# Cross-attentions with folded projections, and a last talking-heads unit searched from below

## The edit

A new helper, `Context`, prepares the context side of a cross-attention. The values of each head are multiplied by that head's rows of the output weights (`fold_values`), so that the turned probabilities, once normalised, give the output directly; query-independent. For the wide attention the keys are also multiplied by the query weights (`fold_keys`), so the scores come from the normalised tokens without queries; this part, and the making and masking of its values, now stands inside the FAVOR attention. A cross-attention normalises the probabilities before they are turned: on GpSimd, for the last half tile on VectorE. Turns have 5 pieces of 128 everywhere (before: 8 of 77 in the wide attention). In FAVOR, V is made token by token without a copy and turn, and the masked features' weights by one VectorE instruction where GpSimd had 16.

In the talking heads, the groups of the last unit that have fewer than 120 scores are kept with their sign changed and searched from below, in (width - 64) // 8 + 1 rounds instead of 8 (2, 3, 4, 5, 6, 7 for six groups; the last two keep 8); a `min` over the row replaces the first maximum for the exponential. For the last two groups, choosing and weights are VectorE's (before: GpSimd's); the last copy is shared by ScalarE and VectorE, and the last projection follows in halves. The warming products in the last rounds of the program are taken out.

The diff, cut to its core:

```diff
+class Context:
...
+    def fold_keys(self, pe, i, bank, KM):
+        if i == 0:
+            pe.wait_ge(self.k_masked, 2)
+        c, _ = self.pieces["wq"]
+        for j in range(3 * i, min(3 * i + 3, self.nj)):
+            ins = pe.matmul(bank(i)[:, j % 3 * 2 * SC:(j % 3 + 1) * 2 * SC], self.w[:, c + j * P:c + (j + 1) * P],
+                            KM[:, 2 * j:2 * j + 2, :].rearrange("p a s -> p (a s)"), start=True, stop=True)
+        ins.then_inc(self.k_folded, 1)
+    def keep_keys(self, act, i, bank):
+        n = min(6, NH - 6 * i)
+        act.wait_ge(self.k_folded, i + 1)
+        act.activation(self.K[:, 6 * i:6 * i + n, :].rearrange("p h s -> p (h s)"), bank(i)[:, 0:n * SC], ACT.Copy).then_inc(self.k_kept, 1)
+    def fold_values(self, pe, i, bank):
+        if i == 0 and not self.wide:
+            pe.wait_ge(self.v_masked, 2)
+            pe.wait_ge(self.v_cleared, 1)
+        c, _ = self.pieces["wo"]
+        for x in range(4 * i, min(4 * i + 4, 2 * NCHUNK)):
+            half, part = divmod(x, NCHUNK)
+            out = bank(i)[:, x % 4 * P:(x % 4 + 1) * P]
+            if self.wide:
+                pairs = [j for j in range(4) if 2 * SC * j < P * (part + 1) and 2 * SC * (j + 1) > P * part]
+                for j in pairs:
+                    at, y = STRIP[j] + P * part - 2 * SC * j, c + (4 * half + j) * P
+                    ins = pe.matmul(out, self.VM[:, half, at:at + P], self.w[:, y:y + P], start=(j == pairs[0]), stop=(j == pairs[-1]))
+            else:
+                ins = pe.matmul(out, self.VM[:, half, P * part:P * (part + 1)], self.w[:, c:c + P], start=True, stop=True)
+        ins.then_inc(self.v_folded, 1)
+    def keep_values(self, act, i, bank):
+        n = min(4, 2 * NCHUNK - 4 * i)
+        act.wait_ge(self.v_folded, i + 1)
+        act.activation(self.VW.rearrange("p a c n -> p (a c) n")[:, 4 * i:4 * i + n, :].rearrange("p c n -> p (c n)"),
+                       bank(i)[:, 0:n * P], ACT.Copy).then_inc(self.v_kept, 1)
...

+                def scores(u):
+                    t, half = divmod(u, 2)
+                    if not wide and u < 2:
+                        pe.wait_ge(q_kept, 1)
+                        pe.wait_ge(context.k_masked, u + 1)
+                    if u >= 2:
+                        pe.wait_ge(shifted, u - 1)
+                    for g in range(2):
+                        h0 = half * HU + g * G
+                        ins = pe.matmul(ps_s[:, 2 * (u % 2) + g, 0:G * SC], (xnT if wide else QT)[:, t * P:(t + 1) * P],
+                                        context.K[:, h0:h0 + G, :].rearrange("p h s -> p (h s)"), start=True, stop=True)
+                    ins.then_inc(scored, 1)
...
+                def weigh(u):
+                    t, half = divmod(u, 2)
+                    if u < NU - 1:
+                        pe.wait_ge(kept, 2 * u + 2)
+                    else:
+                        pe.wait_ge(kept, 2 * u + 1)
+                        pe.wait_ge(last_kept, 1)
+                    if u == 0:
+                        pe.wait_ge(context.v_kept, 3)
+                    if half == 0 and t >= 2:
+                        pe.wait_ge(added, t - 1)
+                    out = ps_o[:, t % 2, 0:D]
+                    for c in range(NCHUNK):
+                        ins = pe.matmul(out, PTs[:, u % 3, c, :], context.VW[:, half, c, :], start=(half == 0 and c == 0), stop=False)
+                    ins.then_inc(weighed, 1)
+                    if half:
+                        pe.matmul(out, core.ones[:, :], core.row(rows["bo"]), start=False, stop=True).then_inc(out_made, 1)
                 if not wide:
...
-                        pe.matmul(result, core.ones[:, :], core.row(rows["bo"]), start=False, stop=True).then_inc(out_made, 1)
+                    context.keys(pe, bank_k)
+                    context.values(pe, bank_v)
+                    c, _ = pieces["wq"]
+                    pe.matmul(ps_s[:, 2, 0:nt * P], st.w[:, c:c + P], xnT[:, 0:nt * P], start=True, stop=True).then_inc(q_made, 1)
+                for r in range(NU + LAG_WEIGH):
+                    if r < NU:
+                        scores(r)
+                    if r == 1:
+                        for i in range(3):
+                            context.fold_values(pe, i, bank_vw)
+                    if 0 <= r - LAG_WEIGH:
+                        weigh(r - LAG_WEIGH)
+                    if 0 <= r - LAG_TURN < NU:
+                        turn(r - LAG_TURN)
                 ahead.tensor(pe, next_bank, ps_o[:, 0, 0:P], (0, 0))
...

+                def maxima(u):
+                    dve.wait_ge(scored, u + 1)
+                    dve.tensor_reduce(top(u), bank_s(u), AX, ALU.max).then_inc(topped, 1)
+                def shift(u):
+                    dve.wait_ge(topped, u + 1)
+                    if u >= 2:
+                        dve.wait_ge(exped, u - 1)
+                    dve.tensor_tensor(sc[:, u % 2].rearrange("p (g h) s -> p g h s", g=2), bank_s(u),
+                                      top(u).unsqueeze(3).to_broadcast([P, 2, G, SC]), ALU.subtract).then_inc(shifted, 1)
+                def sums(u):
+                    dve.wait_ge(exped, u + 1)
+                    chain.done(dve.tensor_reduce(den[:, u, :], by_head(u), AX, ALU.add))
+                    chain.wait()
+                    dve.reciprocal(rden[:, u, :], den[:, u, :]).then_inc(summed, 1)
+                def residual(t):
...
+                        context.mask_keys(dve, half, bank_k, context.K)
+                    for half in range(2):
+                        context.mask_values(dve, half, bank_v)
+                for r in range(NU + LAG_ADD - 1):
+                    if r >= LAG_ADD and (r - LAG_ADD) % 2 == 0:
+                        residual((r - LAG_ADD) // 2)
+                    if r < NU:
+                        maxima(r)
+                    if 1 <= r <= NU:
+                        sums(r - 1)
+                    if r == NU:
+                        dve.wait_ge(summed, NU)
+                        normalise(dve, NU - 1, last_normed)
+                    if r < NU:
+                        shift(r)
+                    if r == NU + 1:
+                        u = NU - 1
                         dve.wait_ge(turned, 2 * u + 2)
                         if u >= 3:
-                            dve.wait_ge(weighted, u - 2)
+                            dve.wait_ge(weighed, u - 2)
                         n = len(PARTS[1])
-                        dve.tensor_copy(PTs[:, u % 3, NCH - n:NCH, :].rearrange("p h s -> p (h s)"),
-                                        ps_t[0:CW, use_no["turn", u, 1] % NB, 0:n * P]).then_inc(kept_v, 1)
-                        if wide:
-                            dve.tensor_reduce(den[:, u, :], probabilities(u), AX, ALU.add).then_inc(summed, 1)
-                    u = r - LAG_WEIGH
-                    if 0 <= u < NU:
-                        if wide:
-                            dve.wait_ge(summed, u + 1)
-                            chain.done(dve.reciprocal(rden[:, u, :], den[:, u, :]))
-                            dve.wait_ge(weighted, u + 1)
-                        else:
-                            dve.wait_ge(weighted, u + 1)
-                            chain.done(dve.reciprocal(rden[:, u, :], outputs(u)[:, :, dh]))
-                        chain.wait()
-                        if u >= 4:
-                            dve.wait_ge(o_turned, u - 3 if wide else (u - 4) // 2 + 1)
-                        dve.tensor_tensor(O[:, u % 4, :].rearrange("p (h d) -> p h d", h=HU),
-                                          outputs(u)[:, :, 0:dh],
-                                          rden[:, u, :].unsqueeze(2).to_broadcast([P, HU, dh]), ALU.mult).then_inc(o_ready, 1)
+                        dve.tensor_copy(PTs[:, u % 3, PARTS[1][0]:NCHUNK, :].rearrange("p c s -> p (c s)"),
+                                        ps_t[:, 1, 0:n * P]).then_inc(last_kept, 1)
...

                         turn(t + 2)
+                    if t == 0:
+                        context.keys(pe, context_k)
+                    if t == 2:
+                        context.values(pe, context_v)
                 pe.wait_ge(o_ready, NT)
                 for t in range(NT):
                     ins = pe.transpose(ps_t[:, t * P:(t + 1) * P], O[:, t, :], ident)
                 ins.then_inc(o_turned, 1)
+                for i in range(2):
+                    context.fold_keys(pe, i, context_f, KM)
                 pe.wait_ge(oT_ready, 1)
                 for t in range(NT):
                     pe.matmul(bank_out(t), OT[:, t * P:(t + 1) * P], st.piece("wo"), start=True, stop=False)
                     pe.matmul(bank_out(t), core.ones[:, :], core.row("a1_bo"), start=False, stop=True).then_inc(out_made, 1)
-                ahead.tensor(pe, next_bank, ps_n[:, 0:P], (0, 0))
+                pe.wait_ge(context.v_masked, 2)
+                context.fold_keys(pe, 2, context_f, KM)
+                pe.wait_ge(context.k_kept, 3)
```

(102 more changed lines are left out.)

464 lines of the change are left out of this document (217 added, 247 removed).

## The computation

```python
# cross-attention of layer 1 (wide; those of layers 0, 2 and 3 have dh = 8, biases, no gate)
xn = _layernorm(x, ln_gamma, ln_beta)
q = (xn @ w_q).reshape(B, SQ, NUM_HEADS, DIM_HEAD)
k, v = jnp.split(context @ w_kv, 2, axis=-1)          # then split into heads
scores = jnp.einsum('bqhd,bkhd->bhqk', q * SCALE, k)
attn = jax.nn.softmax(scores, axis=-1)
out = jnp.einsum('bhqk,bkhd->bqhd', attn, v).reshape(B, SQ, INNER)
return (out @ w_out + b_out) * jnp.tanh(gate[0])

# talking heads of layer 2: 64 memory keys before the 128 of a block, causal
dots = jnp.einsum('bhij,hk->bkij', jnp.einsum('bhid,bhjd->bhij', q, k) * SCALE, pre_proj)
dots = jnp.where(causal[None, None], mask_value, dots)
kth = jax.lax.top_k(dots, 64)[0][..., -1:]
attn = jax.nn.softmax(jnp.where(dots < kth, mask_value, dots), axis=-1)
attn = jnp.einsum('bhij,hk->bkij', attn, post_proj)
out = jnp.einsum('bhij,bhjd->bhid', attn, v)           # then joined, @ Wout.T + bout
```

## The kernel as it stood

| what | value |
|---|---|
| time, median of 3 | 1055.18 us (1055.09 to 1058.34) |
| profiled execution: its time, its span | 1055.07 us, 1053.3 us |
| cross-attention of layer 0, first product | 93.4 us |
| FAVOR attention, first product; its first feature product | 183.6 us; 191.9 us |
| wide cross-attention, first product to last addition | 229.2 to 295.4 us |
| last maximum of the talking heads, last addition | 789.2 us, 806.4 us |
| cross-attention of layer 2, first product to last addition | 810.0 to 847.4 us |
| VectorE in 680 to 780 us | 99.5% busy |
| TensorE in 780 to 789 us: busy, granted clock | 9.00 of 9.00 us, 0.50 |
| TensorE in 789 to 810 us: busy, granted clock | 17.07 of 21.00 us, 0.90 |
| TensorE in 245 to 290 us: busy, granted clock | 41.29 of 45.00 us, 1.00 |
| weighing in the narrow attentions (L1071), 72 columns | 24.9 us for 200 passes |
| half tile on VectorE: maximum, subtraction, sums, reciprocal | 0.80, 0.80, 0.78, 0.19 us |
| GpSimd, one step over 120 and over 128 scores (L2122) | 0.44, 0.46 us |
| turning 5 pieces in a narrow half tile (L1053) | 0.71 us |

### One profiled run, no edit

The page is one execution under the profiler, slowest core; times in us unless marked ns, Lnnn a source line. Parts: engine busy times, 40 slices in busy tenths (PEclk is TensorE's granted clock), DMA queues, the critical chain, the costliest instruction groups (busy, mean ns, idle before and its releaser), DMA issues. The chain is left out here.

```text
span 1053.3 us, 15694 instructions; the slowest of 8 cores (1049.5 to 1053.3 us)
## 1 busy us (share of the span) xinstructions
PE 857.8 (81%) x4936; PEld 673.3 (64%) x4936; DVE 698.2 (66%) x2526; ACT 413.3 (39%) x997; POOL 307.8 (29%) x512
## 2 busy tenths in 40 slices
PE   6898897879989887778586785867898889899887
PEld 3565766447869765556475574756776758666567
DVE  4655645547631259999999999999991721454255
ACT  3552342313244355444343343334332344453333
POOL 1000031310021215354635455546571011210013
PEclk9897989869989899989899797989568979879889
DMA  4003000222030000000000000000001220000030
GB/s 116 1 1 120 2 22 1 81 70 91 1 115 1 11 1 1 1 1 1 1 1 1 0 2 1 1 1 2 2 1 61 104 90 1 11 1 1 26 110 7
DMA packets 2820, 27.95 MB, mean 27 GB/s; under 512 B 561, under 2 KB 817, under 8 KB 1714
## 3 DMA queue, kind: packets, MB, share of 16 engines
q1 hardware_dynamic: 2738, 26.94, 7.4%
HBM read 26.81 MB, written 0.13 MB: 26 GB/s over the span
## 5 line engine op out<-in xcount | busy, mean ns | idle before, releaser
L2434 DVE MAX8 top<-arena_even 128x8 f32<-128x192 f32 (+30 forms) x473 | 163.2, 386 | 0.0
L2439 DVE MATCH_REPLACE8 arena_even<-top,arena_even 128x264 f32<-128x264 f32 (+46 forms) x409 | 153.3, 382 | 0.0
L221 POOL TENSOR_TENSOR ln_rstd<-ln_var,consts 128x1 f32<-128x1 f32 x44 | 25.0, 568 | 389.0 <-DVE ln_var L191 386.9
L2327 ACT ACTIVATE arena_odd<-Dk,nb 128x264 f32<-128x264 f32 (+31 forms) x64 | 36.1, 564 | 145.5 <-POOL Dk L2122 145.3
L2207 PE MATMUL ps_c<-post_over,arena_odd 128*128 128x128 f32 (+1 forms) x384 | 71.4, 321 | 16.4 <-ACT AT L2347 9.3
L1524 DVE SCALAR_TENSOR_TENSOR X<-ps_y,cw,X 128x128 f32<-128x128 f32 x90 | 25.7, 345 | 82.4 <-PE ps_y L1354 82.4
L2186 PE MATMUL ps_m<-arena_even 128*128 128x264 f32 (+55 forms) x112 | 47.4, 510 | 40.2 <-ACT arena_even L2301 40.2
L2207 PEld LDWEIGHTS ps_c<-post_over,arena_odd 128*128 128x128 f32 (+1 forms) x384 | 55.0, 208 | 26.4 <-issue 12.9
L2035 PE MATMUL ps_c<-QB,KT 128*128 128x128 f32 (+1 forms) x336 | 51.5, 317 | 22.9 <-ACT AT L2347 22.1
L2120 POOL TENSOR_SCALAR Dk<-Dt,kth 128x520 f32<-128x520 f32 (+24 forms) x25 | 49.4, 1976 | 70.5 <-DVE kth L2450 70.5
L2035 PEld LDWEIGHTS ps_c<-QB,KT 128*128 128x128 f32 (+1 forms) x336 | 47.6, 220 | 23.6 <-issue 23.5
(11 more groups left out here) (421 smaller groups left out, 2140.2 us busy)
## 6 DMA issues: line engine op xcount, KB each, us to landing
arena_even<-w_dram SPq DMA_DIRECT2D x1, 4180.0 KB, 16.0
arena_odd<-w_dram SPq DMA_DIRECT2D x1, 4100.0 KB, 15.4
arena_odd<-w_dram SPq DMA_DIRECT2D x1, 3460.0 KB, 13.5
arena_even<-w_dram SPq DMA_DIRECT2D x1, 3076.0 KB, 12.6
arena_even<-w_dram SPq DMA_DIRECT2D x1, 2944.0 KB, 12.0
arena_odd<-w_dram SPq DMA_DIRECT2D x1, 2306.0 KB, 10.3
arena_even<-w_dram SPq DMA_DIRECT2D x1, 2057.5 KB, 9.5
arena_even<-w_dram SPq DMA_DIRECT2D x1, 1024.0 KB, 10.2
```

What stands on the lines that cost most here:

```text
L2327: act.activation(A[:, g % 4, 0:w], Dk[:, g % 3, 0:w], ACT.Exp, bias=nb[:, g % 4:g % 4 + 1], scale=scale, accum_out=den[:, g % 4:g % 4 + 1] ...
L2434: dve.max(eight(g, r, half), source(g, r, half)).then_inc(step[g % 2], 1)
L2439: dve.match_replace(source(g, 1, half), eight(g, r, half), source(g, r, half), -BIG).then_inc(step[g % 2], 1)
```

## On the chip

The kernel now needs 0.67% less time.

| | before | after |
|---|---|---|
| median of 6 runs | 1055.47 us (1054.05 to 1058.34) | 1048.61 us (1046.03 to 1065.2) |
| ratio of the runs, 95% interval | | 0.9933 (0.9921 to 0.9946) |
| profiled execution: time, span | 1055.07, 1053.3 us | 1047.59, 1045.8 us |
| granted clock of TensorE, median of each die | 0.880, 0.879 | 0.854, 0.855 |

The kernel became 0.67% faster, 7 us, where 46 us had been forecast. The ratio leaves out the run of 1065.2 us, in which one die was disturbed.

What follows compares the result with a forecast made beforehand. TensorE was taken to pace the cross-attentions, with a long opening, and VectorE's search the talking heads. Gains of 31 (wide), 8 (narrow) and 10 us (talking heads), less 3 (FAVOR), make 46 us: 1009.0 us, range 998 to 1022.

Steps and rivals of the forecast that it cites:

- The wide attention: Wide cross-attention: keys folded during FAVOR let scores start at once; eight half tiles, value folding and ending make 35 us, 31 gained.
- The opening: Start of the wide cross-attention: scores can start at once; before, first product at 229.2 us, first maximum at 245.8.
- TensorE's 3.3 us: Wide cross-attention: TensorE's time per half tile, for two score products (1.20 us), five turns (about 0.7) and five weighings (about 1.3).
- The narrow attentions: Narrow cross-attentions: score work stays, spreading and output turn go; about 3 us for each whole one, 2 for the half, 8 together.
- GpSimd's normalisation: Cross-attention half tiles: normalising the probabilities on GpSimd takes about 2 us and should not set the pace.
- The forecast's strongest way to a slower end: Normalisation of 5 us or more paces all 28 half tiles, removed warming leaves the tail at half clock: 1062 us; slower 0.02.
- FAVOR: FAVOR attention: saves some 4 us in its opening, takes in keys, values, masks and folds, 7 us exposed: 3 us lost.
- The talking heads: Talking heads: shorter search in the last unit and a tail without warming products, choosing moved to VectorE: 10 us for both.
- the shorter search: Last unit of the talking heads: 21 of 64 search rounds vanish at 0.83 us each, less six reductions: 7 us.
- this half clock: Talking heads: TensorE, full at half clock in 780 to 789 us, will soak up some of the earlier end.

## Review

### Why the prediction was wrong

**The main cause.** The change was forecast at 1009.0 us and took 1048.6, because ScalarE's program has the copies of a turned half tile behind the exponential of a half tile two further on. With this one pair of calls exchanged in the changed kernel it took 1013.25 us. The kernel before had the copy ahead of the exponential, and the change turned this round. The forecast summed the durations of each engine's instructions and took the busiest engine for the pace. It never followed the order in which one engine takes up work whose inputs come from different engines.

**How the order costs.** In the new loop VectorE takes the sums of the half tile before between a maximum and its subtraction, so the exponential comes late (this is read from the program and the trace; no run took the sums elsewhere). The copies, whose input had been there for up to 2.6 us, come later still, and the weighing, the next turn and the next scores follow in TensorE's order. TensorE waited 20.7 us for copies in the whole kernel, and 5.4 us with the order exchanged, on the slowest core of each. The loop thus goes through all three engines, and none of them is full: in the narrow attention of layer 2 TensorE was busy for 40.8 of 50.35 us, at half clock for part of them, VectorE for 28.2.

**What the clock added.** TensorE's granted clock in this stage was 0.74 where it had been 0.88. It stood at the lower level (1.2 GHz) for the first 10 us of the stage, as it had for the first 7 before the change. It was then at the upper one (2.4 GHz), fell to the lower after the 2.3 us wait ahead of the first weighing, came back some 3 us later, and fell again, to the end of the stage, after a wait of 1.9 us. With idle products in the gaps, order unchanged, the clock was 0.91 and the stage took 44.0 us; one core of the changed kernel that happened to have 0.89 took 44.8; the exchanged order at 0.91 took 38.9. Of the 11.5 us between 50.35 and 38.9, at least 6.4 went with the clock, since the idle products take time too, and at most 5.1 with the waits alone. The Trainium skill ("TensorE: Matmul & The Clock Gate", Part 1) says that the clock's default state is throttled and that activity releases it; the trace agrees: with 234 passes in place of 190 the clock was 0.91 in place of 0.74, and the stage took 44.0 us in place of 50.35. The same page of the Trainium skill ("HAM oscillation — how this bites in real kernels") names waits between bursts of products as the way into it, there waits for DMA; here they were waits of 2.3 and 1.9 us for another engine's copy.

**The wide attention: 31 us forecast, 25.4 measured, 32.2 with the copies first.** The opening went as forecast: the first maximum came 2.6 us into the stage and not 16.6. The half tiles did not pass at TensorE's 3.3 us, from the same order of copies: there too TensorE waited 2.33 us ahead of the first weighing.

**The narrow attentions: 8 us of gain forecast, 23.3 us of loss measured.** This is the step that failed, 31 of the 40 us of the miss. The words were that they "keep their score work, lose spreading and the output turn". With the copies first the two whole ones gained 1.9 and 2.2 us, and the half one with its feed-forward still lost 1.3; so the mechanism was real but its size was put too high even without the fault. The forecast had left out that the narrow attentions fold their values too. In layer 2, TensorE's time for spreading (2.34 us), output turn (1.20) and output product (1.90) went, and folding (2.93) and 0.65 us more of weighing came, with the copies first: by these busy times 1.9 us are left, and the passes fell only from 194 to 190. With the old narrow attentions put back the kernel took 1024.88 us: the rest of the change is worth 30 us by itself, 3 of which came with a better clock in a stage that no edit touched.

**GpSimd's normalisation: right that it does not pace, for another reason than given.** It took 1.22 us, not the estimated 2. With it left out of all four attentions, the narrow stage was 50.35 us long, as with it. The forecast's strongest way to a slower end, 1062 us, put the trouble there, and it was in the wrong place: the wait was one step further on.

**FAVOR: 3 us of loss forecast, 1.5 measured**, the right mechanism with its size a little high.

**The talking heads: 10 us forecast, 4.5 measured.** The forecast gave 7 us to the shorter search. With the old search put back (copies first) the stage kept its 445.3 us: the last maximum came 4.6 us later, the rest was 4.6 us shorter. The search had ceased to set the end, since TensorE, in the last unit at half clock, had its products of the unit before still to do; in the changed kernel VectorE stood still for 4.45 us waiting for it. The forecast had named this half clock and had taken too little off for it. What was gained is in the main the removal of the warming products: put back, they cost 3.9 us, although they did bring the clock up (last projection 1.96 us against 2.42). The moved choosing and the halved last projection had no run of their own.

**Not settled.** Why the clock is up on one core and down on another at the same place in the same program was not tried. The new order is not the only way down: with the old narrow attentions put back, two of eight cores took 43.7 and 43.8 us for the one in layer 2, at a clock of 0.79, where the others took 41.2 or 41.9. The change also gave ScalarE the part of the copies that VectorE had made before, and no run had that alone. The 1.6 us gained in the first stage fit the load that was taken out (the next issue on the queue comes 1.45 us earlier): with the old narrow attentions and this load back, the stage took 92.4 us, where it had taken 91.8 before and 90.2 after the change.

### What to carry to other kernels

When a loop is reordered over several engines, write for each engine the order of its work beside the moment at which each input is ready, and put first what is ready first: a sum of busy times does not see a copy that waits behind a later exponential. When a loop is rewritten, compare this order with that of the old loop as well: here one pair of calls had changed places. Idle gaps of TensorE were paid twice here, once as waits and once as slower products after them, so a granted clock that falls from one profile to the next can be a sign of new waits, to be looked for in the stage where it falls. A shorter search or stage is worth only what the engine behind it can take up; ask what it still has to do at that moment, and at which clock.

### What the runs showed of the hardware

That the same stage of the same program takes 44.8 us on one core and 50.35 on another, at granted clocks of 0.89 and 0.74, was not expected to be so large. It also reaches stages that no edit touched: the self-attention of layer 3 took 78.2 us at 0.87 and 74.9 at 0.93. A lower clock can be of another kind too: in one execution of the kernel without the normalisation two cores stood at a steady 0.81, neither of the two levels, from 286 to 346 us, and the feed-forward of layer 1 took 66 us there, where it took 58.4 on five other cores at 0.97 or 0.98. Differences of 3 us or so in a whole kernel's time need the clock of each stage beside them before they are given to an edit. GpSimd's product of 616 elements by a broadcast factor took 1.22 us, less than the 2 us worked out from its steps over 120 to 128 scores, and less than its 1.41 us for a sum of 576 scores with 576 others in the talking heads; VectorE took 0.80 us for the same product.
